# One of eight products with B made on ScalarE with time on the partitions, and every second product with C on GpSimd

**Profiler page.** One profiled execution on the slowest core, in us unless ns is written; L12 is line 12 of the kernel. 1 busy time (PEld: TensorE's weight loads), 2 busy tenths in 40 slices (PEclk: granted clock), 3 DMA queues, 4 the chain that ended last, 5 costly groups with the idle time before them and its releaser, 6 DMA issues.

```text
span 2562.9 us, 23590 instructions; the slowest of 8 cores (2554.9 to 2562.9 us)
## 1 busy us (share of the span) xinstructions
PE 1836.2 (72%) x6866; PEld 807.1 (31%) x6866; DVE 2266.9 (88%) x2341; ACT 1362.6 (53%) x2179; POOL 2183.1 (85%) x700
## 2 busy tenths in 40 slices
PE   2666677666767667667776666776568999788788
PEld 1211222221222212212222211222124554688577
DVE  3499999999999999999999999999969999799578
ACT  0566666666666666665666656666422222444422
POOL 1499999999999999999999999999949899565056
PEclk9788778788788877878887887878679999899789
DMA  5566666566666656666665666665510000000101
GB/s 154 91 108 112 103 118 102 91 95 108 110 114 109 98 90 100 113 104 116 106 95 92 109 109 103 118 100 94 98 46 1 1 1 1 1 1 1 34 21 46
DMA packets 123248, 205.72 MB, mean 80 GB/s; under 512 B 23792, under 2 KB 28912, under 8 KB 121968
## 3 DMA queue, kind: packets, MB, share of 16 engines
q1 hardware_dynamic: 120288, 202.72, 46.7%
q10 hardware_dynamic: 2832, 1.49, 0.3%
HBM read 13.29 MB, written 4.19 MB: 7 GB/s over the span
## 4 chain that ended last, share of the span: by engine, by line
POOL 37%; PE 21%; issue 15%; DVE 11%; DMA 7%; SPq 5%; ACT 3%; ACTq 1%; POOLq 0%; DVEq 0%
PE bank L419 21%; POOL arena L991 14%; POOL arena L981 12%; DMA arena<-arena 6%; POOL over L1000 5%; SPq L360 4%; DVE v_part L1270 3%; POOL arena L972 3%; POOL over L1003 3%; DVE arena L1128 1%; POOL over L1006 1%; DVE arena L1280 1%; DVE stats L1050 1%; DVE xres L1289 1%; ACTq L696 1%
## 5 line engine op out<-in xcount | busy, mean ns | idle before, releaser
L1128 DVE TENSOR_TENSOR_SCAN arena<-bank,state,arena 128x512 f32<-128x512 f32 x1024 | 1227.5, 1263 | 133.8 <-ACT bank L726 65.5
L981 POOL TENSOR_TENSOR arena<-arena 128x2048 f32<-128x2048 f32 x256 | 1155.2, 4539 | 33.5 <-DMA arena<-arena 33.5
L726 ACT ACTIVATE bank<-arena,a_neg 128x512 f32<-128x512 f32 x1024 | 703.6, 691 | 608.9 <-DVE arena L1128 603.8
L419 PE MATMUL bank<-arena,w_c 128*128 128x512 f32 x704 | 404.1, 710 | 194.9 <-DVE arena L1144 193.0
L991 POOL TENSOR_TENSOR arena<-arena 128x2048 f32<-128x2048 f32 x112 | 506.0, 4518 | 42.1 <-ACT state L715 42.1
L419 PE MATMUL bank<-arena,sum_sel 128*32 128x512 f32 x2048 | 350.2, 781 | 167.1 <-DVE arena L1136 127.4
L1136 DVE TENSOR_TENSOR arena<-arena,bank 128x2048 f32<-128x2048 f32 x144 | 325.8, 2263 | 0.0
L419 PEld LDWEIGHTS bank<-arena,w_c 128*128 128x128 f32 x704 | 158.6, 231 | 395.4 <-DVE arena L1144 221.3
L419 PE MATMUL bank<-v_part,w_hl 128*128 128x256 f32 x1728 | 229.1, 293 | 36.3 <-DVE v_part L1270 33.8
L419 PEld LDWEIGHTS bank<-v_part,w_hl 128*128 128x128 f32 x1728 | 219.5, 200 | 52.0 <-DVE v_part L1270 41.8
L1237 DVE TENSOR_TENSOR over<-bank,arena 128x512 f32<-128x512 f32 x288 | 185.5, 683 | 11.7 <-PE bank L419 10.5
(11 more groups left out here) (137 smaller groups left out, 2255.4 us busy)
## 6 DMA issues: line engine op xcount, KB each, us to landing
arena<-arena SPq DMA_DIRECT2D x512, 256.0 KB, 4.6
arena<-arena SPq DMA_DIRECT2D x768, 64.0 KB, 3.9
xres<-in_x SPq DMA_DIRECT2D x8, 1024.0 KB, 11.8
out<-arena SPq DMA_DIRECT2D x16, 256.0 KB, 2.0
arena<-over SPq DMA_DIRECT2D x32, 64.0 KB
arena<-in_w SPq DMA_DIRECT2D x2, 576.0 KB, 5.1
arena<-in_t_rot SPq DMA_DIRECT2D x1, 1024.0 KB, 5.9
arena<-in_conv_rows ACTq DMA_DIRECT2D x1, 512.0 KB
```

The source lines that it names most:

```text
L419: return pe.matmul(dst, lhs, rhs, start=start, stop=stop)
L726: act.activation(da_ps[i % DA_BANKS][:, :], delta_rep[h][:, d, :], ACT.Exp, scale=a_neg[:, QUADS * k + d:QUADS * k + d + 1]).then_inc(S["d ...
L981: pool.tensor_tensor(chain[q % X_BUFS], du_rep[h], b_sb[g].unsqueeze(1).broadcast_to([C, QUADS, T]), ALU.mult).then_inc(S["drive_ready"], 1)
L1128: dve.tensor_tensor_scan(x, da_ps[i % DA_BANKS][:, :], x, state[:, QUADS * k + d:QUADS * k + d + 1], ALU.mult, ALU.add).then_inc(S["scan_r ...
```

**Old kernel.**

| what | before |
|---|---|
| median time of 3 runs | 2565.14 us (2564.21 to 2565.32) |
| time of the profiled execution | 2564.66 us |
| its span (slowest core; cores 2554.9 to 2562.9) | 2562.9 us |
| VectorE busy | 2266.9 us (88%) |
| GpSimd busy | 2183.1 us (85%) |
| TensorE busy | 1836.2 us (72%) |
| ScalarE busy | 1362.6 us (53%) |

**Computes.**

```python
def mamba(xn, W_in, conv_w, conv_b, W_xproj, W_dt, b_dt, A_log, D, W_out):   # xn: (4, 16384, 128)
    xin, z = split(xn @ W_in.T, 2)                         # 256 channels each
    u = silu(causal_depthwise_conv(xin, conv_w) + conv_b)  # 4 taps along time
    dt, Bm, Cm = split(u @ W_xproj.T, [8, 24])             # ranks 8, 16 states, 16 states
    delta = softplus(dt @ W_dt.T + b_dt)
    A = -exp(A_log)                                        # 256 x 16
    def step(h, (d_t, B_t, C_t, u_t)):
        h = exp(d_t[..., None] * A) * h + (d_t * u_t)[..., None] * B_t[:, None, :]
        return h, einsum('bdn,bn->bd', h, C_t)
    y = scan(step, over time) + u * D
    return (y * silu(z)) @ W_out.T

x = x + mamba(layer_norm(group_norm(x)))    # layer 0: time runs over the 128 x 128 pixels
x = x + kernel_per_pixel_conv(group_norm(x))  # layer 1
x = x + gated_conv3x3(group_norm(x))          # layer 2
x = x + spectral_plus_conv3x3(group_norm(x))  # layer 3
```

**Modification.** The drive of unit 1 of each tile is not made by GpSimd any more. TensorE turns the first half of delta*u, and dts with its rows of B, in blocks of 128 time steps, so that time lies on the partitions; there B is one number for each partition, and ScalarE writes 16 scaled copies of 128 columns into SBUF (partly in a free zs buffer). TensorE turns these back, four blocks for each of the unit's four banks, into the PSUM banks that otherwise hold decays. ScalarE writes the decays of that unit into the chain buffer, and the scan takes its two operands the other way round. GpSimd makes the product with C for every odd unit, so for four in each tile where it was three and four in turn. Four weight matrices of layer 0 lie in memory that later layers use for other things, and c_sel keeps two selectors of four. The diff, cut to its core:

```diff
+TURNED, BLOCKS = 1, T // C
...
-    "b0": -4, "b1": -3, "b2": -2, "b3": -1, "c1": -1, "c3": 1,
+    "b0": -4, "b1": -3, "b2": -2, "b3": -1, "bt": -5, "turn": -3, "c1": -1, "c3": 1,
...
-    t, k = divmod(q, UNITS)
-    return k in (1, 3, 5) or (k == 7 and t % 2 == 1)
+    return q % 2 == 1
+
+
+def turned(q):
+
+    return q % UNITS == TURNED
+
+
+def driven(n):
+
+    return n - (n + UNITS - 1 - TURNED) // UNITS
...
+        turn_late = halves()
+        b_turned = take(BLOCKS * STATES).rearrange("p (b s) -> p b s", b=BLOCKS)
...
+        def turn_block(t, b):
+            return (zs[(t + 1) % ZS_BUFS] if b < HALVES else turn_late)[:, b % HALVES, :]
...
-                            sp.wait_ge(S["drive_ready"], UNITS * (t - 1) + GROUPS + g + 1)
+                            sp.wait_ge(S["drive_ready"], driven(UNITS * (t - 1) + GROUPS + g + 1))
...
@@ -441,7 +455,39 @@
                 pe.wait_ge(S["dts_ready"], t + 1)
                 if vectored(q):
                     pe.wait_ge(S["prod_ready"], vectored(q))
-                mm(c_ps[:, :], c_sel[:, k % GROUPS, :], dts[t % 2]).then_inc(S["cbc_ready"], 1)
+                pe.wait_ge(S["bt_ready"], min(t + 2, TILES) if k >= GROUPS else t + 1)
+                pe.wait_ge(S["dut_ready"], min(t + 2, TILES) if k > GROUPS else t + 1)
+                mm(c_ps[:, :], c_sel[:, k % GROUPS // 2, :], dts[t % 2]).then_inc(S["cbc_ready"], 1)
+
+
+            def turn_rates(t):
+                pe.wait_ge(S["dts_ready"], t + 1)
+                if t:
+                    pe.wait_ge(S["prod_ready"], vectored(UNITS * (t - 1) + 3))
+                for b in range(BLOCKS):
+                    m = pe.transpose(c_ps[:, C * b:C * (b + 1)], dts[t % 2][:, C * b:C * (b + 1)], ident)
+                m.then_inc(S["bt_ps"], 1)
+
+
+            def turn_du(t):
+                pe.wait_ge(S["du_ready"], t + 1)
+                pe.wait_ge(S["bt_ready"], t + 1)
+                if t:
+                    pe.wait_ge(S["prod_ready"], vectored(UNITS * (t - 1) + 5))
+                for b in range(BLOCKS):
+                    m = pe.transpose(c_ps[:, C * b:C * (b + 1)], du[:, 0, C * b:C * (b + 1)], ident)
+                m.then_inc(S["dut_ps"], 1)
+
+
+            def turn_back(q, d):
+                t, i = q // UNITS, QUADS * q + d
+                pe.wait_ge(S["dut_ready"], t + 1)
+                if i >= DA_BANKS:
+                    pe.wait_ge(S["scan_ready"], i - DA_BANKS + 1)
+                for b in range(BLOCKS):
+                    m = pe.transpose(da_ps[i % DA_BANKS][:, C * b:C * (b + 1)],
+                                     turn_block(t, b)[:, C * d:C * (d + 1)], ident)
+                m.then_inc(S["turn_ready"], 1)
...
+                q = unit(w + 1)
+                if q is not None and turned(q):
+                    turn_back(q, QUADS - 1)
...
+                t = tile_at(w, "bt")
+                if t is not None:
+                    turn_rates(t)
+                t = tile_at(w, "turn")
+                if t is not None:
+                    turn_du(t)
...
+                q = unit(w + 2)
+                if q is not None and turned(q):
+                    for d in range(QUADS - 1):
+                        turn_back(q, d)
...
                 act.wait_ge(delta_in[h], rep_done * (t + 1))
-                if i >= DA_BANKS:
-                    act.wait_ge(S["scan_ready"], i - DA_BANKS + 1)
-                act.activation(da_ps[i % DA_BANKS][:, :], delta_rep[h][:, d, :], ACT.Exp,
+                if turned(q):
+                    dst = chain[q % X_BUFS][:, d, :]
+                    if q >= X_BUFS:
+                        act.wait_ge(S["sums_done"], q - X_BUFS + 1)
+                else:
+                    dst = da_ps[i % DA_BANKS][:, :]
+                    if i >= DA_BANKS:
+                        act.wait_ge(S["scan_ready"], i - DA_BANKS + 1)
+                act.activation(dst, delta_rep[h][:, d, :], ACT.Exp,
                                scale=a_neg[:, QUADS * k + d:QUADS * k + d + 1]).then_inc(S["da_ready"], 1)
+
+
+            def turned_drive(t, b):
+                act.wait_ge(S["dut_ps"], t + 1)
+                if t:
+                    act.wait_ge(S["turn_ready"], QUADS * t)
+                if t >= 2:
+                    act.wait_ge(S["proj_ready"], t - 1)
+                dst = turn_block(t, b).rearrange("p (d s) -> p s d", s=STATES)
+                for s in range(STATES):
+                    a = act.activation(dst[:, s, :], c_ps[:, C * b:C * (b + 1)], ACT.Copy, scale=b_turned[:, b, s:s + 1])
+                if b == BLOCKS - 1:
+                    a.then_inc(S["dut_ready"], 1)
...
                 if t >= ZS_BUFS:
                     act.wait_ge(S["proj_ready"], t - ZS_BUFS + 1)
+                if t:
+                    act.wait_ge(S["turn_ready"], QUADS * t)
                 for n, h in enumerate((1, 0)):
...
             def after_decay(w, n):
+                t = tile_at(w, "bt")
+                if t is not None and n == 2:
+                    act.wait_ge(S["bt_ps"], t + 1)
+                    if t:
+                        act.wait_ge(S["dut_ready"], t)
+                    act.activation(b_turned, c_ps[:, :].rearrange("p (b r) -> p b r", b=BLOCKS)[
+                        :, :, B_ROW + TURNED:B_ROW + DS:STATES], ACT.Copy).then_inc(S["bt_ready"], 1)
+                t = tile_at(w, "turn")
+                if t is not None and n > 0:
+                    turned_drive(t, n - 1)
+                t = tile_at(w - 1, "turn")
+                if t is not None and n == 0:
+                    turned_drive(t, BLOCKS - 1)
...
                     if t:
                         act.wait_ge(du_in[n], rep_done * t)
+                        act.wait_ge(S["dut_ps"], t)
...
                 for n in range(QUADS):
                     i = QUADS * (w + 1) + DA_BANKS + n
                     if 0 <= i < QUADS * NUNITS:
-                        decay(i)
+                        if not (n == 0 and turned(i // QUADS)):
+                            decay(i)
+                        if n == QUADS - 1 and turned(i // QUADS):
+                            decay(i + 1)
...
                 q = unit(w + 2)
-                if q is not None:
+                if q is not None and not turned(q):
                     t, k = divmod(q, UNITS)
                     h, g = divmod(k, GROUPS)
                     pool.wait_ge(b_in[g], spread_done * (t + 1))
...
                 i = QUADS * q + d
                 dve.wait_ge(S["da_ready"], i + 1)
                 if d == 0:
-                    dve.wait_ge(S["drive_ready"], q + 1)
+                    if not turned(q):
+                        dve.wait_ge(S["drive_ready"], driven(q + 1))
                     if q >= UNITS:
                         dve.wait_ge(S["st_saved"], q - UNITS + 1)
                 x = chain[q % X_BUFS][:, d, :]
-                dve.tensor_tensor_scan(x, da_ps[i % DA_BANKS][:, :], x,
+                pair = da_ps[i % DA_BANKS][:, :], x
+                if turned(q):
+                    dve.wait_ge(S["turn_ready"], QUADS * (q // UNITS) + d + 1)
+                    pair = x, da_ps[i % DA_BANKS][:, :]
+                dve.tensor_tensor_scan(x, *pair,
                                        state[:, QUADS * k + d:QUADS * k + d + 1],
                                        ALU.mult, ALU.add).then_inc(S["scan_ready"], 1)
```

More of the change, by code:

```diff
@@ L170, in build @@
         ident, center, meanmat, groupmat = (square[:, C * k:C * (k + 1)] for k in range(4))
-        c_sel = sb("c_sel", [C, GROUPS, C])
+        c_sel = sb("c_sel", [C, GROUPS // 2, C])
         sum_sel = sb("sum_sel", [C, C // QUADS])
+        with nc.sbuf_tensor("w_early", [C, 4 * HALVES * C], F32) as w_early:
+            w_z, w_x, w_out, w_skip = (w_early[:, HALVES * C * k:HALVES * C * (k + 1)] for k in range(4))
+            w_x, w_out, w_skip = (v.rearrange("p (h c) -> p h c", h=HALVES) for v in (w_x, w_out, w_skip))
         hl = [sb(f"hl{p}", [C, T], F32R) for p in range(2)]
         w_c = sb("w_c", [C, D_CONV, HALVES * C])
-        w_z = sb("w_z", [C, HALVES * C])
-        w_x = sb("w_x", [C, HALVES, C])
         w_dt = sb("w_dt", [C, HALVES, C])
-        w_out = sb("w_out", [C, HALVES, C])
-        w_skip = sb("w_skip", [C, HALVES, C])
         a_neg = sb("a_neg", [C, UNITS * QUADS])
@@ L201, in carve @@
             return take
-        with nc.sbuf_tensor("arena0", [C, 31264], F32) as arena0:
+        with nc.sbuf_tensor("arena0", [C, 32304], F32) as arena0:
             take = carve(arena0)
@@ L300, in build @@
             xc_ready z_ready u_ready zs_ready xdbl_ready dts_ready dt_ready abs_done relu_done exp_done
-            sp_ready delta_ready du_ready skip_done cbc_ready drive_ready da_ready
+            sp_ready delta_ready du_ready skip_done cbc_ready drive_ready da_ready bt_ps bt_ready dut_ps dut_ready turn_ready
             scan_ready st_saved prod_ready pprod_ready sums_done gate_done proj_ready x0_upd
@@ L390, in _ @@
                         if t:
```

(6 more changed lines are left out.)

**Predicted.** The prediction took GpSimd to set layer 0's pace, VectorE close behind; tiles falling from 55.4 to 53.2 us save 73 us over 32 tiles, giving 2492, and 0.3 us a tile of short waits makes 2500 us, between 2472 and 2545.

**Effect.** New time over old: 1.0303, so slower.

The changed kernel takes 2643.55 us (median of 4 runs, lowest 2642.38) against 2564.88 for the kernel before in the same comparison: 1.0303 times as long, 95% interval 1.0284 to 1.0323. It was forecast 65 us faster and is 79 us slower.

What follows compares the result with a forecast made beforehand.

Steps and rivals of the forecast that it cites:

- GpSimd's work: Layer 0 scan stage: one product with B (4.54 us) off, half a product with C (2.26) added, falling 2.28 to 51.4 us.
- VectorE's to 50.8 (50.6): Layer 0 scan stage: VectorE loses half a product of 2.26 us, so 1.13 us a tile, and falls to 50.6.
- The prediction's tile of 55.4 us: Layer 0 scan stage before the change: 202 products with B in 1400 us are 25.25 tiles, so 55.4 us each.
- The copies on ScalarE: Layer 0, each tile: 16 copies of 128 columns at 0.29 us and a small one, together about 4.8 us.
- VectorE's wait for decays: Layer 0: the turned unit's four decays stand ready during ScalarE's SiLU tables, where VectorE waits about 2 us a tile.
- GpSimd's idle time of 1.75 us a tile: Layer 0 scan stage: if GpSimd keeps this idle time, a tile takes 53.2 us and 32 tiles save 73 us.
- 0.3 us added for crowded slots on ScalarE: Layer 0, each tile: short waits where turned blocks crowd ScalarE's slots lose about 0.3 us, moving 2492 to 2500 us.
- where the prediction had 0.4: TensorE in layer 0: 24 turns of a 128x128 block a tile at 0.4 us with weight load, together 10 us.
- not 48: TensorE in layer 0: 10 us of turns on top of 38.2 us a tile, staying below the pace.
- The rival that came true in kind: Layer 0: TensorE, blocked in order behind scans, delivers late; each tile grows 1 us, about 2597 us; slower had chance 0.12.
- the 53.2 that the prediction added up: Layer 0 scan stage: forecast tile of 53.2 us, with GpSimd's work at 51.4 us and its idle 1.75 us kept.

**Why the prediction was wrong.**

**What it had right.** GpSimd's work was to fall by one product with B less half a product with C; it fell to 51.7 us a tile (51.4 forecast), and VectorE's to 50.8 (50.6). The prediction's tile of 55.4 us came from a count of products in 1400 us; from start to start it is 55.75. The copies on ScalarE cost 1.24 to 1.34 us for four, 5.2 us a tile (4.8 forecast). VectorE's wait for decays went from 51.8 us in 1400 to 10.4, the direction that the prediction had given for the turned unit.

**The step that failed** was to keep GpSimd's idle time of 1.75 us a tile as it was, with 0.3 us added for crowded slots on ScalarE, and so to forecast 2500 us. The kernel took 2643.55. Idle time rose to 6.4 us on GpSimd and to 7.3 on VectorE. The pace was no longer set by either engine's work but by a loop through ScalarE, one PSUM bank and TensorE's queue.

**The main cause: the bank of C is held by the copies, and TensorE's program stands behind it.** TensorE turns delta*u into the bank in which C is made, ScalarE takes about 7.4 us from the first of its 16 copies to the last, since they lie in slots between decays, and TensorE waits 8.9 us a tile ahead of the next selector matmul, with both convolutions, the sums and the turning back behind it in program order. In the kernel before it stood 6.3 us at this place for the input of the first convolution, with the selector already done; now that convolution starts 12.6 us behind the scans of its step and not 8.4, and the second 20.1 and not 17.3. Moving the same 16 copies one slot earlier, nothing else, cut the tile from 58.02 to between 54.6 and 54.9 us, and took cores whose granted clock was not pulled down from about 2628 us to 2524 to 2540, below the 2555 to 2563 of the kernel before. The end of the copies came 3.4 us sooner and the tile got 3.1 to 3.4 us shorter. Making the copies shorter in their old places (one plain copy for four, which leaves out three of the four rates) brought their end forward by 2.0 us and shortened the tile by 1.7.

The Trainium skill says of this queue, in TensorE: Matmul & The Clock Gate, Architectural detail: the array is 16× 32×32, not 1× 128×128, that it is a partial reorder window which can pull weight loads ahead of matmuls. The trace shows no matmul that passed the selector in the 8.9 us, though the input of the first convolution was ready more than 2 us before the bank was.

**Not the cause.** VectorE's largest new wait, 4.2 us a tile for the banks that are turned back, is not what sets the tile: with those turns ahead of the second convolution it fell to 1.3 us, and the tile stayed at 58.02. That order puts the second convolution 2.2 us later behind the scans, so what a turning back that comes earlier at no cost to others would give isn't known. GpSimd's wait for transfers rose too, from 13.4 us in 1400 to 63.2, but with the copies early it is 76.3 in a tile that is shorter than before the change. The amount of work added to TensorE is small: twelve turns back take 1.47 us, 0.12 each, where the prediction had 0.4; TensorE was busy 40.1 us a tile, not 48. Letting the first convolution pass the selector started it 4.2 us sooner, as early behind the scans as in the kernel before, and left the tile at 58.02: it then took 6.54 us at the lower clock, C came 5.1 us late to VectorE and not 2.1 as in the changed kernel, and the second convolution started no sooner. So it isn't the late first convolution alone, but all that stands behind the hold.

**The clock takes a part.** Behind the 8.9 us wait TensorE runs at the granted clock 0.50. Four kernels (the changed one, the turns ahead of the second convolution, strided copies of 512 columns, the selector behind the first convolution) all take 58.02 or 58.03 us a tile, while the first convolution took 4.84, 5.70, 5.17 and 6.54 us in them, against 3.60 at full clock; why the tile keeps this length through all four is not shown. With the gap filled by matmuls that add zero, cores that kept a mean clock of 0.89 or more span 20 to 42 us less than the 2628 without. On all eight cores that kernel took 2654.48 us, no gain. The kernel before paid for a slow convolution too (5.27 us behind a wait of 6.2), so the clock isn't new. With the gap filled in both kernels and a mean clock of 0.885 or more, the median core spans 2603 us with the change and 2550 without: So when the half clock is gone, 53 us of the loss remain on such cores, where it is 69 without filling, and they go when the copies and the turning back come earlier in the filled kernel (2544 us). The Trainium skill, TensorE: Matmul & The Clock Gate, HAM oscillation — how this bites in real kernels, tells of a loop whose waits between bursts of matmuls send TensorE back to the half rate each time. The granted clock of 0.50 inside and behind the gap agrees.

**The rival that came true in kind.** The prediction named the way to the slow side: TensorE blocked in order, 1 us a tile, 2597 us, and gave it too little weight, 0.12. The loop lost 2.3 us a tile. The blocking wasn't behind scans, as it was put there, but behind ScalarE's hold of a bank that TensorE needed next, a wait written plainly in the diff: the selector of units above 4 waits for the copies of the coming tile.

**What stays open.** Giving the product with C of unit 7 to GpSimd in every tile was not tried alone. It can't by itself be the cause of the loss, since with it in place and earlier copies a tile takes 54.6 to 54.9 us. That is still 1.4 us or more above the 53.2 that the prediction added up, and on the whole chip nothing is gained: with the copies and the turning back both earlier the kernel took 2577.15 us, 1.0022 (0.999 to 1.0054) of the kernel before, with six cores of the profiled run at 2530 to 2537 us, and two, whose mean granted clock was 0.81, at 2578 and 2581. How much less than 55.75 the tile could be with both engines' work at 51.7 and 50.8 wasn't settled either; what remains of GpSimd's idle time there is mostly a wait of 3.0 us a tile for transfers (76.3 us in 1400), where the kernel before had 0.5.

**What to carry to other kernels.**

When work is moved to an idle engine, follow the buffer through which it goes, here a PSUM bank that another product shares: count how long it is held from first write to last read, with the slots of the reading engine, and look at what stands behind the next user of it in program order. Busy sums tell only what the time could be; a new wait for a semaphore ahead of a convolution is a term of the sum. When a wait vanishes in a variant and the tile keeps its length, that wait was not the limit, but look what else the variant moved before you call it a symptom.

**What the runs showed of the hardware.**

- ScalarE's copy of 512 columns from PSUM (128 columns read four times) takes 1.16 to 1.19 us when it writes every fourth element and 0.67 to 0.69 when it writes neighbours, with the same count and the same source. Four strided copies of 128 take 1.24 to 1.34, so here they lose little to their count and much to their stride.
- TensorE's turns of a 128x128 block run at 0.12 us each when they follow one another (twelve in 1.47 us), though their row gives a mean of 275 ns for one.
- Four kernels of different order settled on the same 58.02 us a tile (58.03 in one), while the first convolution behind the idle gap took between 4.84 and 6.54 us in them. Work that started 4.2 us sooner there (the 6.54) gained nothing. Not every longer one had started sooner: the 5.70 us one started as late behind the scans as the 4.84 us one. Why the tile keeps its length stays open.
- In these runs steadier work of TensorE on eight cores was not granted the full clock on all of them. With the gap filled, the clock stood at 0.81 during dense work, and a convolution took 4.38 us, against 3.60; with early copies some cores fell to mean clocks of 0.81 to 0.83 and spans of 2585 to 2606 us in the profiled run, beside cores at 0.88 and 2530 in the same run. The kernel before ran with all cores at about 0.84 in most runs. The Trainium skill, TensorE: Matmul & The Clock Gate, Seeing it yourself, tells of a peak-current limiter at 13/16 (0.8125) of the clock for a die on which three cores run dense matmuls. The 0.81 agrees with it. That whole dies go together agrees in part with the run with early copies, where the dies had median clocks of 0.88 and 0.82; but in the profiled run with the copies and the turning back both earlier, cores 6 and 7 had a mean clock of 0.81 and cores 4 and 5 of the same die 0.87, and there the measurement decides.
